# Column maxima of the first quantization: eight transposed banks on TensorE in place of two reductions across the token tiles on VectorE

### Which function is being tuned?

```python
amax_x = jnp.max(jnp.abs(x), axis=0)          # per column, over 512 tokens
amax_w = jnp.max(jnp.abs(w), axis=0)
s = jnp.maximum(jnp.sqrt(jnp.maximum(amax_x, EPS) / jnp.maximum(amax_w, EPS)), EPS)
xs, ws = x / s, w * s
x_scale = jnp.maximum(jnp.max(jnp.abs(xs), axis=-1, keepdims=True), EPS) / QMAX
w_scale = jnp.maximum(jnp.max(jnp.abs(ws), axis=-1, keepdims=True), EPS) / QMAX
x_q = jnp.clip(jnp.round(xs / x_scale), -QMAX, QMAX)
w_q = jnp.clip(jnp.round(ws / w_scale), -QMAX, QMAX)
return x_q @ w_q.T * x_scale * w_scale.T
```

### What does the change do?

The two `tensor_reduce` across the tiles (L1154) and their semaphore are gone. TensorE transposes all 16 blocks of each input, four token tiles of one 128-column block to a bank, so that a bank holds 128 columns x 512 tokens; VectorE reduces each bank with the absolute value to one column of `mx`. `cmax1` takes eight uses of the banks where it took two. The reductions in `smooth1` are gone, and so is a wait of ScalarE that had kept `Bs` free for the maxima. The order of the stages stays.

```diff
--- before.py
+++ after.py
@@ -112,7 +112,7 @@
 
 
 
-TAKES = {"ctx_t": [CK], "in_proj": [1] * T, "x_proj": [1], "y_add": [T], "dt_proj": [T], "cmax1": [1, 1], "xt_x": [T], "smooth1": [2], "hid": [1] * DK,
+TAKES = {"ctx_t": [CK], "in_proj": [1] * T, "x_proj": [1], "y_add": [T], "dt_proj": [T], "cmax1": [DK, DK], "xt_x": [T], "smooth1": [2], "hid": [1] * DK,
          "quant1": [DK, DK, 1], "mix": [1], "gateup": [T], "mix_t": [1], "cmax2": [1], "vx": [2] * T, "smooth2": [1], "out": [1] * T,
          "quant2": [CK, CK, 1], "down": [T], "ln_f": [T, 1], "up0": [1] * GROUPS, "up1": [1] * GROUPS, "dn0": [1, 1, 0, 0], "dn1": [1, 1, 0, 0]}
 
@@ -154,7 +154,7 @@
        "x_proj_p": 1, "x_proj_a": 1, "x_proj_v": 6, "dt_proj_p": T, "dt_proj_a": 2 * T + 3, "soft_v": 1, "soft_g": 2 * T,
        "evB": NS, "castB": NS, "castC": NS, "exp": SLOTS, "scan": SLOTS, "cmul": SLOTS, "dbu": SLOTS, "ysum": SLOTS,
        "y_gate_v": 2, "y_add_p": T, "y_add_v": T, "y_init": T,
-       "cmax1_v": 2, "cmax1_p": 2, "smooth1_r": 2, "smooth1_v": 5, "smooth1_g": 1, "smooth1_p": 2, "du_g": T,
+       "cmax1_p": 2 * DK, "smooth1_r": 2 * DK, "smooth1_v": 5, "smooth1_g": 1, "smooth1_p": 2, "du_g": T,
        "quant1_m": 2, "quant1_v": QUANT_SCALE + 2, "quant1_r": 2 * T, "quant1_p": 2 * DK + 1, "quant1_a": 2 * DK + 1, "gateup_p": T, "gateup_v": T,
        "silu_a": 1, "silu_v": 2, "cmax2_v": 2, "cmax2_p": 1, "smooth2_r": 1, "smooth2_v": 5, "smooth2_g": 1, "smooth2_p": 1,
        "quant2_m": 2, "quant2_v": QUANT_SCALE + 2, "quant2_r": 2 * T, "quant2_p": 2 * CK + 1, "quant2_a": 2 * CK + 1,
@@ -238,7 +238,6 @@
         soft_w = ring[:, 4:8, :]
         Bs = sb("Bs", [P, 2, L])
         ctxT = Bs
-        cm = Bs
         xdbl = du[0:2 * NS + DR, 2, :]
         bc3 = sb("bc3", [3 * 2 * NS, L], BF16)
         rest = du[0:2 * NS, 0, :]
@@ -556,8 +555,6 @@
 
             def evac_b(b, n):
                 after(act, "castB", b, n + 1)
-                if n < 2:
-                    after(act, "cmax1_p", b, n + 1)
                 after(act, "dbu", b, (n - 1) * T)
                 nc.scalar.activation(Bs[:, n % 2, :], bcB[:], ACT.Copy).then_inc(sems["evB"], 1)
 
@@ -787,11 +784,15 @@
                     cast_b(b, (i - B_CAST[0]) // T)
 
             def cmax1(b, when, a):
-                after(pe, "cmax1_v", b, a + 1)
-                bank = main_slot("cmax1", a, b, pe, when)
+                if a == 0:
+                    after(pe, "norm_q", b, T)
+                else:
+                    after(pe, "f_d", b, 16)
                 for k in range(DK):
-                    m = turn(bank[:, k * P:(k + 1) * P], cm[:, a, k * P:(k + 1) * P])
-                m.then_inc(sems["cmax1_p"], 1)
+                    bank = main_slot("cmax1", a * DK + k, b, pe, when)
+                    for i in range(T):
+                        m = turn(bank[:, i * P:(i + 1) * P], (f_sb if a else xn)[:, i, k * P:(k + 1) * P])
+                    m.then_inc(sems["cmax1_p"], 1)
 
             def spread(bank, j, column):
 
@@ -1146,23 +1147,15 @@
                 stats("ln_q", "q", xc, b)
 
             def cmax1(b, when, a):
-                after(dve, "in_proj_p", b, T)
-                if a == 0:
-                    after(dve, "norm_q", b, T)
-                else:
-                    after(dve, "f_d", b, 16)
-                nc.vector.tensor_reduce(cm[:, a, :], (f_sb if a else xn[:]).rearrange("p i d -> p d i"), AX_X, ALU.max,
-                                        apply_absolute_value=True).then_inc(sems["cmax1_v"], 1)
+                for k in range(a * DK, (a + 1) * DK):
+                    after(dve, "cmax1_p", b, k + 1)
+                    nc.vector.tensor_reduce(mx[:, k:k + 1], main[:, SLOT["cmax1", k], :], AX_X, ALU.max,
+                                            apply_absolute_value=True).then_inc(sems["smooth1_r"], 1)
 
             def smooth(stage, nk):
                 def go(b, when, piece):
                     v, g = stage + "_v", stage + "_g"
-                    if stage == "smooth1":
-                        for a in range(2):
-                            after(dve, "cmax1_p", b, a + 1)
-                            nc.vector.tensor_reduce(mx[:, a * DK:(a + 1) * DK], main[:, SLOT["cmax1", a], :].rearrange("p (k t) -> p k t", k=DK),
-                                                    AX_X, ALU.max).then_inc(sems["smooth1_r"], 1)
-                    else:
+                    if stage == "smooth2":
                         after(dve, "cmax2_p", b, 1)
                         nc.vector.tensor_reduce(mx[:, 0:2 * CK], main[:, SLOT["cmax2", 0], :].rearrange("p (k t) -> p k t", k=2 * CK),
                                                 AX_X, ALU.max).then_inc(sems["smooth2_r"], 1)
```

### Where does the old version spend its time?

The page is one execution under the profiler, slowest core; times in us unless marked ns, Lnnn a source line. Parts: engine busy times, 40 slices in busy tenths (PEclk is TensorE's granted clock), DMA queues, the critical chain, the costliest instruction groups (busy, mean ns, idle before and its releaser), DMA issues.

```text
span 1243.4 us, 13299 instructions
## 1 busy us (share of the span) xinstructions
PE 902.8 (73%) x3948; PEld 499.6 (40%) x3956; DVE 912.6 (73%) x1132; ACT 644.3 (52%) x922; POOL 772.7 (62%) x625
## 2 busy tenths in 40 slices
PE   4423237897858589988858588988868588989588
PEld 2112115364335236554334235554234335545243
DVE  4788998869387998669387988678487988687311
ACT  2656346645736345846736345837636345837120
POOL 0158889977172779987171779977071769997000
PEclk9657558898788589988888679988887679999779
DMA  7303000000000003110000002210000001200000
GB/s 218 135 1 135 0 18 1 4 31 1 35 0 1 1 1 123 64 37 1 35 0 1 1 1 106 82 37 1 4 31 1 1 1 60 111 1 1 1 0 34
DMA packets 25806, 40.80 MB, mean 33 GB/s; under 512 B 7076, under 2 KB 9672, under 8 KB 25208
## 3 DMA queue, kind: packets, MB, share of 16 engines
q1 hardware_dynamic: 25720, 39.80, 9.0%
HBM read 35.60 MB, written 4.19 MB: 32 GB/s over the span
## 4 chain that ended last, share of the span: by engine, by line
PE 33%; DVE 22%; issue 18%; ACT 12%; POOL 11%; DMA 1%; SPq 0%; DVEq 0%; POOLq 0%; ACTq 0%
PE main L734 9%; PE main L916 8%; DVE ring L1137 6%; PE main L969 4%; PE main L682 3%; POOL ring L421 3%; POOL y L446 3%; DVE ring L1131 3%; PE main L750 2%; ACT fq L666 2%; PE main L764 1%; POOL ring L428 1%; PE main L757 1%; ACT L567 1%; POOL delta L430 1%
## 5 line engine op out<-in xcount | busy, mean ns | idle before, releaser
L446 POOL TENSOR_TENSOR y<-y,ring 128x512 f32<-128x512 f32 x256 | 342.5, 1339 | 157.7 <-ACT y L555 86.6
L1137 DVE TENSOR_TENSOR_SCAN ring<-dA,ring 128x512 f32<-128x512 f32 x256 | 310.7, 1214 | 60.5 <-ACT dA L567 54.8
L421 POOL TENSOR_TENSOR ring<-du,Bs 128x512 f32<-128x512 f32 x256 | 337.3, 1320 | 1.7 <-ACT Bs L562 0.9
L567 ACT ACTIVATE dA<-delta,A_c 128x512 f32<-128x512 f32 x256 | 174.0, 688 | 193.7 <-DVE ring L1137 192.5
L916 PE MATMUL main<-late,fq 128*128 128x512 f32 x512 | 234.2, 616 | 0.7 <-ACT fq L666 0.7
L1131 DVE TENSOR_TENSOR ring<-ring,bcC 128x512 f32<-128x512 f32 x256 | 168.7, 660 | 40.9 <-PE bcC L784 40.9
L734 PE MATMUL main<-hb,w_hl 128*128 128x256 f16 x1536 | 184.1, 282 | 19.2 <-ACT fq L666 10.5
L734 PEld LDWEIGHTS main<-hb,w_hl 128*128 128x128 f16 x1536 | 153.7, 101 | 52.5 <-ACT fq L666 13.6
L916 PEld LDWEIGHTS main<-late,fq 128*128 128x128 f32 x512 | 100.5, 198 | 126.8 <-issue 124.7
L428 POOL TENSOR_TENSOR ring<-ring,du 128x512 f32<-128x512 f32 x16 | 23.3, 1457 | 122.2 <-ACT ring L546 122.2
L784 PE MATMUL bcC<-bc,pick 96*128 96x512 bf16 x64 | 28.9, 451 | 63.6 <-DVE ring L1131 63.6
(11 more groups left out here) (222 smaller groups left out, 1320.9 us busy)
## 6 DMA issues: line engine op xcount, KB each, us to landing
late<-in_L_ffn_w_dram SPq DMA_DIRECT2D x5, 4096.0 KB, 15.4
xc<-in_x_dram SPq DMA_DIRECT2D x4, 1024.0 KB, 5.2
fq<-in_fside_BxS2xS_dram SPq DMA_DIRECT2D x4, 1024.0 KB, 5.2
out_dram<-x SPq DMA_DIRECT2D x4, 1024.0 KB, 11.9
c_sb<-in_ctx_dram SPq DMA_DIRECT2D x4, 512.0 KB, 10.1
late<-in_L_ffn_V_dram SPq DMA_DIRECT2D x1, 1024.0 KB, 13.5
late<-in_L_ffn_U_dram SPq DMA_DIRECT2D x8, 128.0 KB, 4.8
y<-in_L_ffn_W_dram SPq DMA_DIRECT2D x1, 1024.0 KB, 5.7
```

Source lines behind the costliest of these rows:

```text
L421: nc.gpsimd.tensor_tensor(ring[:, i % RING, :], du[:, e, :], Bs[:, n % 2, :], ALU.mult).then_inc(sems["dbu"], 1)
L446: nc.gpsimd.tensor_tensor(y[:, e, :], y[:, e, :], ring[:, i % RING, :], ALU.add).then_inc(sems["ysum"], 1)
L567: nc.scalar.activation(dA[:, i % 2, :], delta[:, e, :], ACT.Exp, scale=A_c[:, e, n:n + 1]).then_inc(sems["exp"], 1)
L1137: nc.vector.tensor_tensor_scan(r, dA[:, i % 2, :], r, 0.0, ALU.mult, ALU.add).then_inc(sems["scan"], 1)
```

### How long did it take before?

| what | value |
|---|---|
| median of three runs | 1244.68 us |
| the profiled execution | 1245.22 us |
| its span | 1243.4 us |
| TensorE busy | 902.8 us (73%) |
| VectorE busy | 912.6 us (73%) |
| ScalarE busy | 644.3 us (52%) |
| GpSimd busy | 772.7 us (62%) |
| mean granted TensorE clock | 0.826 |

### Did it help?

The edit cost 1.5% of the run time.

The changed kernel takes 1262.55 us (median of four runs, 1259.31 to 1268.32) against 1245.01 us of the kernel before (1242.25 to 1246.61): ratio 1.0148, 95% interval 1.0106 to 1.0191, so 17.5 us slower. The profiled execution took 1261.35 us, its span is 1259.5 us.

A forecast was written before the change was run, and what follows sets the result against it. In three iterations the stretch before the next scan was taken as a chain of waiting engines, its end set by VectorE. Net 5.8 us each: 1244.7 + 17.4 - 1 (first batch) = 1261 us, range 1253 to 1270.

The forecast's parts named there:

- VectorE sets the end there, GpSimd's products being 0.36 us behind: Between a batch's last matmuls and the next scan, VectorE's unbroken work to the gate's statistics delays GpSimd's power by 0.36 us.
- VectorE's reductions end 8.3 us later: In each loop iteration, the maxima wait for transposes behind the down matmuls, ending about 636.2 instead of 627.9 us.
- About 1.8 us come back, as the gate work no longer runs beside GpSimd: In each iteration, the gate's multiply and the statistics behind it no longer run beside GpSimd, giving back about 1.8 us.
- Some 0.7 us come back from the smoothing: In each iteration's smoothing, two 0.65 us reductions disappear, of which some 0.7 us lay on the chain.
- The first batch gains about 1 us: First batch: eight low-clock banks last 9 us against 7.3, but earlier start and shorter smoothing gain about 1 us.
- The other side that the forecast named: GpSimd's products hold the chain, the scan's prefetch absorbs the delay, first batch and smoothing gain: about 1241 us; faster 4%.

### Why was the prediction right?

The forecast was 1261 us; 1262.55 us was measured. **The main cause of the slowdown is the place of the work, not its amount.** The maxima used to be taken on VectorE while TensorE was still at the previous batch's down matmuls; taken from transposed banks, they come behind the last of these, where the gate's work, and with it the next scan, waits for them. With that wait alone added to the kernel before, and no transpose added, the kernel took 1268.3 us against 1244.2 us. With all the transposes kept and the wait removed (the reductions reading other data), it took 1243.6 us.

Point by point, in the third batch, times counted from the start of the softplus's last VectorE instruction. The stretch from there to the quantization's first row reduction holds the change:

- *VectorE sets the end there, GpSimd's products being 0.36 us behind.* Wrong for the kernel before, right for the changed one. Before, VectorE worked without a break only because GpSimd held it up: its 1.16 us instruction of the statistics ended at 634.40 us, GpSimd's last product at 634.38 us. The power started at 21.4 us; it started at 21.3 us with all the transposes kept and the reductions cut loose from them (4.8 us instead of 7.5), and at 21.4 us with the reductions moved behind the statistics. So the 7.5 us of reductions cost at most 0.1 us there. In the changed kernel the power waits 7.66 us for VectorE.
- *VectorE's reductions end 8.3 us later.* Right: at 14.6 us before, at 23.0 us after, 8.4 us. They were forecast to follow the last down matmul at 0.7 us a bank, paced by VectorE; they did, at 0.72 us.
- *About 1.8 us come back, as the gate work no longer runs beside GpSimd.* The size was slightly small: the work from the first routed tile to the end of the gate's statistics took 6.8 us before and 4.7 us after, 2.2 us less. The gate's multiply went from 2.07 to 1.22 us, and one 128x2 instruction from 1.16 to 0.16 us. As GpSimd set the time before, these 2.2 us are the same thing as VectorE's slack behind it: the reductions end 8.4 us later, the power starts 6.3 us later (27.7 instead of 21.4 us). The forecast called a saving what was slack, and the sum is the same either way. The Trainium skill (GPSIMD Engine Reference, Key points) says that GpSimd shares its SBUF interfaces with VectorE, with contention for VectorE instructions with two SBUF inputs or in a two-port mode; by that rule the multiply should be held up only beside GpSimd's work, and the trace agrees: 2.07 us beside it, 1.22 us without.
- *Some 0.7 us come back from the smoothing.* Right, 0.6 us. Net: the gate's second multiply starts 5.6 us later where 5.8 were forecast, the quantization's row reduction 5.8 us, 17.5 us in three iterations.
- *The first batch gains about 1 us.* Mis-sized: it gained 3.2 us (26.7 against 29.9 us). The forecast had eight banks at the low clock, 1.12 us each, 9 us in all; the 32 transposes took 6.9 us. TensorE in the changed kernel (its timeline), and its windows (window: length, busy time and count, granted clock, DMA share, GB/s):

```profile
63.19 3.81 PE L679 MATMUL main<-ident,xn 128*128 128x128 f32 x16
67.02 3.17 PE L679 MATMUL main<-ident,fq 128*128 128x128 f32 x16
```

```profile
63.00:68.00 5.00, 4.96 (x22) 0.50 0.01 3
68.00:70.00 2.00, 1.86 (x13) 0.90 0.00 0
70.00:74.70 4.70, 1.22 (x6) 1.00 0.00 0
```

Most of the difference is the price of a bank: 1.12 us was the length of four transposes standing alone, and in a row, at the same granted clock of 0.50, the first four banks took 3.8 us, 0.96 us each (7.7 us for eight). The rest, some 0.7 us, is the clock, which rose to 1.00 while TensorE did the last banks.

So the sum of the traced terms is 17.5 - 3.2 = 14.3 us. That the forecast of 16.4 us came as near to the measured 17.5 us as it did is luck. The other 1.8 us between the two traced spans lie outside the stretch, where one part lasted 243.6 to 250.6 us over six traces with no order by kernel; what the medians add to that isn't explained.

The other side that the forecast named was that GpSimd's products hold the chain and the scan absorbs the delay. Its first half held in the kernel before, but the slack that this gave VectorE was 2.2 us and the delay 8.4 us; GpSimd then had 7.66 us to spare, and the part behind the stretch did not shrink.

Two reorderings sharpen the cause. With VectorE's reductions moved behind the gate's statistics, its idle time ahead of them fell from 48.1 to 4.8 us, only to rise from 13.0 to 50.6 us ahead of the results of the down matmuls, and the kernel took 1266.9 us: the reductions now stood behind the statistics, which end with GpSimd's last product. With TensorE's transposes moved ahead of the last quarter of those matmuls it took 1252.6 us. What counts is the work that stands behind the event that comes last, not where an engine stands idle.

### What carries over to other kernels?

Before moving work from one engine to another, find the event that comes last in that stretch, here the end of another stage's matmuls, and ask whether the work stood ahead of it or will stand behind it. Work that was free ahead of that event can cost its full length behind it, even if it has become shorter: 7.5 us of reductions for free against 5.6 us on the chain. A large idle time in front of a new instruction points at such a wait, but reordering that engine's list only moves the idle time unless the chain behind the last event gets shorter. And an engine that never stands idle need not be the one that sets the time: look whether its short instructions have become long ones beside another engine.

### What did the runs show of the hardware?

- Transposes alone raised TensorE's clock. After 17.55 us of idle time it did one small transpose and then the 32 of the first batch, and the granted clock, 0.50 from 63 to 68 us, was 0.90 from 68 to 70 us and 1.00 from 70 us on (of the levels 1.2 and 2.4 GHz). The Trainium skill (TensorE: Matmul & The Clock Gate, Part 4, PE-mode transpose) says that the full clock doesn't engage for TensorE's transpose mode. The trace lists these transposes as matmuls with the identity and doesn't show whether that mode was on; for the 128x128 f32 transposes of `nc.tensor.transpose` the full clock did come here, and the measurement decides.
- The form of a VectorE reduction matters: 128x2048 f32 elements reduced across the four tiles, with the token tile as the inner step and 512 results, took 3.63 to 3.78 us; as four rows of 512 in a line, one result each, 2.46 us, and from transposed banks four of 0.69 us, 2.8 us. Order and number of results changed together, so which of them costs isn't shown.
- Beside GpSimd even tiny VectorE instructions were held up: 128x4 elements took 1.22 us while GpSimd ran its products (with VectorE's reductions moved behind the statistics), 0.17 us in the changed kernel, and one of 128x2 elements ended within 0.02 us of GpSimd's product. It goes the other way too: in the kernel before, the gate's multiply took 1.21 us at 637.94 us, and GpSimd's three products, begun at 637.92 us, took 4.81 us, where its 128x512 products took 1.26 to 1.27 us each while VectorE stood idle in the changed kernel, 3.8 us for three.
